# Stack copies issued row offset by row offset, with the fourth image on GpSimd's queue

**Profile.** One profiled execution on the slowest core, in us unless ns is written; L12 is line 12 of the kernel. 1 busy time (PEld: TensorE's weight loads), 2 busy tenths in 40 slices (PEclk: granted clock), 3 DMA queues, 4 the chain that ended last, 5 costly groups with the idle time before them and its releaser, 6 DMA issues.

```text
span 303.0 us, 5636 instructions
## 1 busy us (share of the span) xinstructions
PE 265.1 (87%) x2354; PEld 171.2 (56%) x2354; DVE 180.2 (59%) x354; ACT 135.4 (45%) x272; POOL 35.5 (12%) x29
## 2 busy tenths in 40 slices
PE   8899499999999999998969899999998799678960
PEld 7585133497756768887314499423876465332520
DVE  1779638645667665477105533347667767876974
ACT  2750212548572203352101422579557976453343
POOL 9950010000000000300300000000000000002334
PEclk9999989999999999999969995579999999877995
DMA  7349930000000000000890000000000000000003
GB/s 268 144 124 189 247 152 3 0 3 0 0 2 0 0 2 2 2 0 3 200 244 12 2 0 2 0 3 2 0 2 2 0 2 1 2 0 2 0 2 156
DMA packets 3888, 13.48 MB, mean 44 GB/s; under 512 B 956, under 2 KB 1212, under 8 KB 3596
## 3 DMA queue, kind: packets, MB, share of 16 engines
q1 hardware_dynamic: 3480, 12.02, 13.9%
q0 software_dynamic: 384, 1.11, 1.4%
HBM read 5.06 MB, written 1.18 MB: 21 GB/s over the span
## 4 chain that ended last, share of the span: by engine, by line
PE 62%; DVE 13%; ACT 10%; SPq 7%; issue 3%; DMA 3%; POOL 1%; POOLq 0%; DVEq 0%; ACTq 0%
PE ps L491 5%; SPq L327 5%; PE ps L412 5%; PE ps L691 5%; PE ps L675 4%; PE ps L778 3%; PE ps L707 3%; PE ps L735 2%; PE ps L721 2%; ACT row_boxes L1388 2%; PE ps L828 2%; PE ps L866 2%; PE ps L808 2%; PE ps L821 2%; PE ps L612 2%
## 5 line engine op out<-in xcount | busy, mean ns | idle before, releaser
L412 PE MATMUL ps<-pack 128*128 128x128 f32 x264 | 34.0, 280 | 0.6 <-DVE arena L1022 0.6
L412 PEld LDWEIGHTS ps<-pack 128*128 128x128 f32 x264 | 31.2, 192 | 3.4 <-issue 1.9
L491 PE MATMUL ps<-arena,folded 128*32 128x384 f32 x288 | 25.8, 508 | 4.7 <-DMA arena<-arena 4.7
L399 POOL TENSOR_TENSOR arena<-arena,bufs 128x288 f32<-128x288 f32 x8 | 6.4, 794 | 138.9 <-ACT bufs L1403 138.9
L1388 ACT ACTIVATE row_boxes<-ps 128x768 f32<-128x768 f32 (+1 forms) x21 | 18.6, 904 | 2.1 <-PE ps L821 1.0
L491 PEld LDWEIGHTS ps<-arena,folded 128*32 128x32 f32 x288 | 9.4, 113 | 17.6 <-issue 13.1
L1345 ACT ACTIVATE arena<-ps 50x256 f32<-50x256 f32 x16 | 6.0, 376 | 24.8 <-PE ps L658 24.7
L675 PE MATMUL ps<-arena,pack 128*32 128x500 f32 x96 | 13.4, 700 | 3.6 <-DMA arena<-col_boxes 3.6
L1274 ACT ACTIVATE arena<-arena,pack 128x384 f32<-128x384 f32 x6 | 4.2, 708 | 26.1 <-DVE arena L970 26.1
L1115 DVE TENSOR_SCALAR arena<-ps,pack 128x500 f32<-128x500 f32 x5 | 4.0, 798 | 18.5 <-PE ps L675 12.3
L1385 ACT ACTIVATE arena<-ps 128x768 f32<-128x768 f32 (+1 forms) x10 | 9.0, 897 | 12.9 <-PE ps L828 10.2
(11 more groups left out here) (246 smaller groups left out, 555.2 us busy)
## 6 DMA issues: line engine op xcount, KB each, us to landing
arena<-arena SPq DMA_DIRECT2D x12, 200.0 KB, 4.3
arena<-col_boxes SPq DMA_DIRECT2D x18, 130.0 KB, 4.0
pack<-pack_dram SPq DMA_DIRECT2D x1, 1637.0 KB, 7.7
x_in<-x SPq DMA_DIRECT2D x2, 576.0 KB, 4.9
out<-arena SPq DMA_DIRECT2D x3, 384.0 KB, 2.3
pack<-pack_dram SPq DMA_DIRECT2D x1, 1057.0 KB, 8.3
arena<-arena SPq DMA_DIRECT2D x9, 100.0 KB, 2.2
arena<-col_boxes POOLq DMA_DIRECT2D x6, 130.0 KB, 4.6
```

The costliest lines, as they stand in the source:

```text
L412: pe.matmul(ps[:, at, 0:P], operand, operand, start=True, stop=True)
L491: ins = pe.matmul(ps[C * b:C * (b + 1), at, 0:W], CW[:, g, kx, :], src[:, :, kx:kx + HW], start=(kx == 0), stop=(kx == 2), skip_group_chec ...
```

**Old kernel.**

| What | Value |
|---|---|
| time, median of 3 runs | 303.95 us |
| profiled execution: time / span | 304.91 us / 303.0 us |
| PE busy, share of span | 265.1 us, 87% |
| DVE / ACT / POOL busy | 180.2 / 135.4 / 35.5 us |
| SyncE's issues of the first stack, in the chain that ended last | 5% of the span |
| first stack, part 0: KB of one copy by SyncE, median us to landing | 100, 2.2 |
| first stack, part 1: the same | 200, 4.3 |
| second stack, by SyncE / by GpSimd | 130 KB, 4.0 / 4.6 |

**Reference program.**

```python
# layer 0: attention and depthwise branch, on the normalised input
y   = dwconv3x3(x[:, :16], dw_w, dw_b)                       # 16 channels
qkv = dwconv3x3(conv1x1(x[:, 16:], qkv_w, qkv_b), qdw_w, qdw_b)
...
# layer 2: convolution between the box layer and the up/down filters
x = conv(x, w[32, 32, 3, 3]) + b_conv + bias
x = leaky(upfirdn(x, up_filter)); x = upfirdn(x, down_filter)
```

**Modification.** The helpers `stack` and `stack2` take one row offset and a list of images, and the callers loop over the row offsets outside. In part 1 of the first stack the fourth image's three copies move from SyncE's queue to GpSimd's, behind a wait for all strips of the input, and signal a semaphore of their own. The number of copies and their sizes stay as they were.

```diff
-        def stack(eng, signal, b, lo, hi):
-            for ky in range(3):
+        def stack(eng, signal, ky, images, lo, hi):
+            for b in images:
                 eng.dma_start(REP[C * ky:C * (ky + 1), b, lo * ZS:hi * ZS],
                               X1P[C * b:C * (b + 1), ZS * (ky + lo):ZS * (ky + hi)]).then_inc(signal, 16)
-        def stack2(eng, signal, part, b):
+        def stack2(eng, signal, part, ky, images):
             lo, n = ZROWS * XS * (1 + 2 * part), 2 * ZROWS * XS
-            for ky in range(3):
+            for b in images:
                 eng.dma_start(REP[C * ky:C * (ky + 1), b, lo:lo + n], ...
...
         # SyncE
                 sp.wait_ge(x1_ready, strips)
-                for b in range(B - (part == 0)):
-                    stack(sp, stack_in[part], b, lo, hi_row)
+                for ky in range(3):
+                    stack(sp, stack_in[part], ky, range(B - 1), lo, hi_row)
...
                 sp.wait_ge(xp_ready, chunks)
-                for b in range(B - 1):
-                    stack2(sp, stack2_in[part], part, b)
+                for ky in range(3):
+                    stack2(sp, stack2_in[part], part, ky, range(B - 1))
...
         # GpSimd
             pool.wait_ge(x1_ready, 2 * ROWS // SROWS + 1)
-            stack(pool, last_in, B - 1, 0, 2 * ROWS)
-            pool.wait_ge(stack_in[1], 16 * 3 * B)
-            pool.wait_ge(last_in, 16 * 3)
+            for ky in range(3):
+                stack(pool, last_in[0], ky, (B - 1,), 0, 2 * ROWS)
+            pool.wait_ge(x1_ready, NS)
+            for ky in range(3):
+                stack(pool, last_in[1], ky, (B - 1,), 2 * ROWS, HW)
+            pool.wait_ge(stack_in[1], 16 * 3 * (B - 1))
+            pool.wait_ge(last_in[0], 16 * 3)
+            pool.wait_ge(last_in[1], 16 * 3)
             pool.memset(HI, 0.0).then_inc(zeroed, 1)
...
                 pool.wait_ge(xp_ready, chunks)
-                stack2(pool, last2_in[part], part, B - 1)
+                for ky in range(3):
+                    stack2(pool, last2_in[part], part, ky, (B - 1,))
...
         # TensorE
                 if c < 2:
                     pe.wait_ge(stack_in[0], 16 * 3 * (B - 1))
-                    pe.wait_ge(last_in, 16 * 3)
+                    pe.wait_ge(last_in[0], 16 * 3)
                 else:
-                    pe.wait_ge(stack_in[1], 16 * 3 * B)
+                    pe.wait_ge(stack_in[1], 16 * 3 * (B - 1))
+                    pe.wait_ge(last_in[1], 16 * 3)
```

More of the change, by code:

```diff
@@ L231, in build @@
         stack_in, stack2_in = [sem(f"stack_in{i}") for i in range(2)], [sem(f"stack2_in{i}") for i in range(2)]
-        last_in, last2_in = sem("last_in"), [sem(f"last2_in{i}") for i in range(2)]
+        last_in, last2_in = [sem(f"last_in{i}") for i in range(2)], [sem(f"last2_in{i}") for i in range(2)]
         boxes_ready, boxes_zeroed = sem("boxes_ready"), sem("boxes_zeroed")
```

**Forecast.** The prediction took the slow 32-to-32-partition copies to set the pace where the change acts. Filled idle time of 0.75 us plus half of 1.4 us gave 1.5 us, second stack zero: 303.95 - 1.5 = 302.4 us, range 298.3 to 305.3.

**After the run.** The kernel now needs 1.1% less time.

The kernel after takes 302.94 us (median of 20 runs, 298.43 to 308.29) beside 304.74 us for the kernel before in the same runs (302.71 to 309.50, and one of 375.12): 1.8 us or 0.6% less by the medians. The ratio is 0.9889, with an interval of 0.9853 to 0.9925.

A forecast was written before the change was run, and what follows sets the result against it.

The forecast's parts named there:

- Idle transfer time can be filled, and the two queues raise the rate: First stack: 0.75 us of idle transfer time filled, and 1.18 MB moved in 4.6 us instead of 6.
- All of this comes off the stall before chunk 2: First stack: the 1.5 us saved in all come from TensorE's 4.10 us stall before its third chunk.
- The stall stays, and with it the slow clock behind it: First stack, second half: the 4.10 us stall loses 1.5 us but remains, and so does the slow clock after it.
- The second stack gains nothing from the order: Second stack, later convolution: it gains no queue, only the new order, which was counted as zero.
- The order concentrates writes and so costs half the rate gain: First stack: three copies in a row write the same 32 partitions, so only half of 1.4 us is counted.
- Crowded writes could slow the second stack and make the kernel 2.5 us slower: Second stack: 254 falls to 190 GB/s, costing 2.5 us over 7.5 us; time 306.5 us; chance of slower 0.13.

The follow-up runs named there:

- the one run whose spare multiplications overran: Kernel before, copies unchanged, with 14 spare multiplications before chunk 2's wait and 12 before box 1's; median 302.46 us beside 304.27, ratio 0.9971.

**Why the prediction was right in the time and wrong in part of the way.**

The forecast was 302.4 us, 1.5 us less than before; the median measured is 302.94 us against 304.74, 1.8 us less, with a ratio of 0.9889 (0.9853 to 0.9925). That the two savings agree so well is partly luck: the copies gained about what was counted for them, but a delay of the first half and a change of the clock, neither of which was in the sum, came in beside it.

The main cause of the gain is that the copies of the first stack, with the fourth image on a second queue and issued row offset by row offset, move faster together, and that TensorE then waits less and loses less of its clock. (Chunks 0 and 1 of the first convolution need the first half of the stack, part 0, and chunk 2 is the first that needs the second half, part 1.) From 6 to 15 us after the first issue the DMA engines moved 231 to 242 GB/s in three traces with the new first stack, against 198 to 206 in three with the old one, and the second half landed 19.40 to 19.82 us after the first issue instead of 20.67 to 21.21. In the trace of the kernel after, the one long wait of TensorE, 4.10 us before chunk 2 of the first convolution, is cut into two shorter ones (2.31 us before chunk 0, 0.62 before chunk 2; before, chunk 0 waited 0.65), which is 1.8 us less waiting, and the granted clock stays at 2.4 GHz where it had fallen to 1.2 (chunk 2: 4.08 instead of 5.42 us).

Keeping TensorE busy through that wait with spare multiplications, with every copy as before, took the median from 304.14 to 301.97 us; the new copies with spare multiplications took 300.89. So where the clock is kept up the copies are worth 1.1 us by the medians, and the clock would be the rest of the 1.8. This split is argued and not shown: both medians are of 12 executions that scatter by 5 us and more, and the ratio of 301.97 us to the kernel before, 1.0044 (0.9992 to 1.0095), shows no gain.

Point by point:

- *Idle transfer time can be filled, and the two queues raise the rate.* Right: from 22 to 28 us the DMA engines moved 238 and 245 GB/s instead of 173 and 203. The 1.5 us counted for it is close to the 1.82 us of waiting that the trace saved, and to the 1.2 us by which the second half landed sooner in the mean of three traces each.
- *All of this comes off the stall before chunk 2.* Wrong in the path: part 1 landed 1.8 us sooner (19.40 us after the first issue instead of 21.21), but the fourth image's early copies took transfer time from the first half and chunk 0 began 1.7 us later (10.34 instead of 8.68; 11.24 and 11.59 in two other traces of the new first stack). With those three copies held until the first half had landed, chunk 0 was back at 8.90 us and the kernel no faster than before (305.07 us beside 303.8). The Trainium skill says in "DMA: Bandwidth & Descriptors", section on queues, rings and completion order, that a DMA engine takes turns between the queues that have work for it; the later chunk 0 in all six kernels that issue these copies early (10.34 to 12.09 us, against 8.39 to 8.90 in the five that do not) agrees.
- *The stall stays, and with it the slow clock behind it.* This is the step that failed. In the trace of the kernel after, the waits that were left, 2.31 and 0.62 us, no longer cost the clock, which gave 1.34 us more than the sum held. But the slow clock is not gone from every execution: in a trace with the same first stack and the second stack's order put back, chunk 0 waited 3.56 us and chunks 0 and 1 took 9.67 instead of 7.96 us, and the mean granted clock was below 0.924 in 8 of 20 executions of the kernel after, against 41 of 72 before.
- *The second stack gains nothing from the order.* Right for the copies: with either order box 1, the first piece of the second convolution that needs copies, could begin 10.1 to 10.7 us after the stack's first issue, but for the one run whose spare multiplications overran, and with the second stack's order put back the ratio was the same, 0.9891 (0.9847 to 0.9936, from four executions). The 2.43 us by which the second stack is shorter in the trace after are clock: the dip fell over box 0, which ended before the copies landed in any case, and not over box 1. They are not to be credited to the change: with every copy as before and spare multiplications in the first stack alone, box 1 took 2.72 us too, after a wait of 3.31 us.
- *The order concentrates writes and so costs half the rate gain.* The traces show the opposite. With the queue alone the DMA engines moved 209 and 217 GB/s from 6 to 15 us after the first issue, with the order alone 208, with both 231 to 242. In time, the order alone, on one queue, is slower (1.0087, 1.0045 to 1.013); the queue alone made no difference (303.2 us; 0.9986, 0.9927 to 1.0046); the queue with the order in the first stack took 300.94 us (0.9891). The queue alone had its low clock behind the wait before chunk 0 (chunks 0 and 1: 9.67 instead of 7.96 us); with spare multiplications there it took 300.96 us, and both together, with spare multiplications too, 300.89, although in these two traces chunk 2 ended at 25.62 and 23.78 us. So the order makes the stack faster, and how much of this the time shows, beside the clock, is not settled. Taking the images in reverse instead, so that the queues read different halves of the partitions later in a part, gave 229 GB/s and part 1 at 19.43 us, but chunk 0 at 11.49 us and no gain in time (0.9967, 0.9923 to 1.0011). The Trainium skill's "SBUF" page, section on the DMA port swizzle, puts partitions 0 to 63 on the same eight ports; the rate with the images reversed fits that, but with one trace no run here shows that it is the mechanism.
- *Crowded writes could slow the second stack and make the kernel 2.5 us slower.* Not seen: box 1 began 10.22 to 10.70 us after the first issue with the new order and 10.13 to 10.37 with the old, without the one that overran. The 7.5 us that this sum took up to the gate stand in none of its rows; from the first issue to box 1 the trace before shows 10.37 us.

**What to carry to other kernels.**

A wait of the matrix engine can cost twice: its own length, and the clock of the work behind it; so look at the granted clock in the rows after each wait, in more than one execution, before pricing a change that shortens one. Copies for a later stage that are issued early on a second queue take their transfer time from what the engine needs now: here chunk 0 began 1.7 to 3.4 us later, so check which gate comes first. And before moving copies, try spare multiplications in the stall: here fourteen of them brought, by the medians, about as much as the change (2.2 and 1.8 us), though not by the ratio.

**What the runs showed that was not expected.**

A stall of about the same length did or did not cost the clock: 3.56 us before box 1 did in the kernel before, 3.40 us did not in the kernel with the first stack alone changed; 3.29 us before chunk 2 did with the early copies held back. With spare multiplications in the first stall the dip at the second was gone too, 100 us later, although the 101.0 us in between were the same in all eleven traces to 0.06 us; whether the edit or the execution did that, one trace does not show. One trace is therefore a poor witness for 2.5 us in this kernel: the same kernel before took 298.56 to 307.37 us within one set of 29 executions.
